# Front and attention joined in one program on one memory map, with the first image's row maxima computed inside the front's steps

**Profile.** One profiled execution on the slowest core, in us unless ns is written; L12 is line 12 of the kernel. 1 busy time (PEld: TensorE's weight loads), 2 busy tenths in 40 slices (PEclk: granted clock), 3 DMA queues, 4 the chain that ended last, 5 costly groups with the idle time before them and its releaser, 6 DMA issues.

```text
span 3652.1 us, 61940 instructions
## 1 busy us (share of the span) xinstructions
PE 3485.5 (95%) x24532; PEld 2908.7 (80%) x24532; DVE 2869.3 (79%) x6559; ACT 973.8 (27%) x1542; POOL 555.3 (15%) x795
## 2 busy tenths in 40 slices
PE   6999679999999999599999999999999999999998
PEld 6999635555555555499999999999999999999996
DVE  7888678888888886377778787788778777778876
ACT  2444316555555556111100110110110010011011
POOL 0000213333333333100000000000000000000002
PEclk9999869999999999699999999999999999999999
DMA  5666544344444440210000000000000000000000
GB/s 200 238 214 216 170 101 91 97 110 97 105 98 103 98 103 28 82 55 8 15 22 8 15 22 8 23 15 22 8 15 22 8 15 23 8 18 20 8 8 22
DMA packets 99506, 231.97 MB, mean 64 GB/s; under 512 B 13392, under 2 KB 53968, under 8 KB 99216
## 3 DMA queue, kind: packets, MB, share of 16 engines
q1 hardware_dynamic: 99216, 228.00, 21.4%
HBM read 153.59 MB, written 74.38 MB: 62 GB/s over the span
## 4 chain that ended last, share of the span: by engine, by line
PE 55%; DVE 3%; issue 1%; ACT 0%; POOL 0%; DMA 0%; POOLq 0%; DVEq 0%
PE c_q_ps L1531 12%; PE c_q_ps L1533 12%; PE c_q_ps L1532 12%; PE c_y_ps L1589 4%; PE c_y_ps L1590 4%; PE c_y_ps L1591 4%; PE c_y_ps L1566 2%; PE c_y_ps L1561 1%; DVE c_h_res L1505 1%; PE c_x_ps L1551 1%; PE c_x_ps L1552 1%; PE c_x_ps L1553 1%; PE c_x_ps L1611 1%; PE c_x_ps L1610 1%; PE c_x_ps L1600 1%
## 5 line engine op out<-in xcount | busy, mean ns | idle before, releaser
L1531 PE MATMUL c_q_ps<-c_p_hi,c_xt_hi 128*128 128x384 f32 x2560 | 888.5, 347 | 8.9 <-DVE c_qkv L1349 4.1
L1533 PE MATMUL c_q_ps<-c_p_hi,c_xt_lo 128*128 128x384 f32 x2560 | 868.8, 339 | 0.0
L1532 PE MATMUL c_q_ps<-c_p_lo,c_xt_hi 128*128 128x384 f32 x2560 | 866.2, 338 | 0.0
L713 DVE TENSOR_REDUCE b_neg_max<-b_mx_ps 128x1 f32<-128x512 f32 (+3 forms) x1536 | 684.7, 483 | 100.9 <-PE b_mx_ps L814 76.5
L680 ACT ACTIVATE b_ex<-b_st_ps 128x1024 f32<-128x1024 f32 (+1 forms) x512 | 496.6, 971 | 422.4 <-PE b_st_ps L834 413.5
L1531 PEld LDWEIGHTS c_q_ps<-c_p_hi,c_xt_hi 128*128 128x128 f32 x2560 | 485.2, 190 | 43.7 <-issue 10.6
L1532 PEld LDWEIGHTS c_q_ps<-c_p_lo,c_xt_hi 128*128 128x128 f32 x2560 | 485.6, 190 | 25.2
L1533 PEld LDWEIGHTS c_q_ps<-c_p_hi,c_xt_lo 128*128 128x128 f32 x2560 | 484.9, 189 | 0.0
L811 PE MATMUL b_mx_ps<-b_ks,b_qs 96*128 96x512 bf16 (+3 forms) x1536 | 424.0, 314 | 63.6 <-DVE b_consts_bf L706 25.1
L1352 DVE SCALAR_TENSOR_TENSOR c_qkv<-c_q_ps,c_w,c_qkv 128x384 f32<-128x384 f32 x600 | 368.5, 616 | 103.8 <-PE c_q_ps L1533 99.8
L1352 DVE SCALAR_TENSOR_TENSOR c_qkv_odd<-c_q_ps,c_w,c_qkv_odd 128x384 f32<-128x384 f32 x525 | 323.6, 616 | 92.7 <-PE c_q_ps L1533 78.8
(11 more groups left out here) (213 smaller groups left out, 5407.4 us busy)
## 6 DMA issues: line engine op xcount, KB each, us to landing
a_x_in<-x_t SPq DMA_DIRECT2D x16, 2048.0 KB, 9.5
s_pieces<-a_pieces SPq DMA_DIRECT2D x16, 1920.0 KB, 6.9
b_qs<-s_pieces SPq DMA_DIRECT2D x64, 240.0 KB
b_ks<-s_pieces SPq DMA_DIRECT2D x64, 240.0 KB
s_h<-a_h SPq DMA_DIRECT2D x16, 640.0 KB, 10.3
s_v<-a_v_out SPq DMA_DIRECT2D x16, 640.0 KB, 7.0
b_qs<-s_pieces SPq DMA_DIRECT2D x64, 160.0 KB
b_ks<-s_pieces SPq DMA_DIRECT2D x64, 160.0 KB
```

Source lines behind the costliest of these rows:

```text
L713: last = nc.vector.tensor_reduce(neg_max[:, g % 2, j, to:to + 1], mx_bank[:, unit % 2, col:col + k1 - k0], AX.X, ALU.max, negate=True)
L1531: nc.tensor.matmul(dst, xt_hi[:, s, c, rows], p_hi[:, c, e], start=(c == 0), stop=False)
L1532: nc.tensor.matmul(dst, xt_hi[:, s, c, rows], p_lo[:, c, e], start=False, stop=False)
L1533: last = nc.tensor.matmul(dst, xt_lo[:, s, c, rows], p_hi[:, c, e], start=False, stop=(c == NC - 1))
```

**Starting point.**

| what | value |
|---|---|
| median of three runs | 3651.44 us |
| the profiled execution's own time, its span | 3653.8 us, 3652.1 us |
| TensorE busy | 3485.5 us, 95% of the span |
| VectorE busy | 2869.3 us, 79% |
| ScalarE busy | 973.8 us, 27% |
| GpSimd busy | 555.3 us, 15% |
| mean granted TensorE clock | 0.971 |
| load of one image's x, store of one image's h, from issue to landing | 9.5 us, 10.3 us |

**Reference program.**

```python
h = einsum('bhid,oi,od->bho', x, weighted_sum, weight)      # x: [16, 512, 256, 4]
h = concatenate([h, txt], axis=1)                           # [16, 640, 256]
h = h + attention(layernorm(h))      # 16 heads of 16, causal, float32; Wq, Wk, Wv, Wo with biases
h = h + experts(layernorm(h))        # 16 routed projections to q, k, v, one attention, 16 output projections
```

**Modification.** The two functions no longer open blocks of their own; one block holds both, and each engine runs the front's instructions and then the attention's. All buffers get fixed addresses on one map, in which front and attention share regions, and one tensor of eight PSUM banks serves both. The tokens and the projections now take turns on a ring of four banks (before: two and three). The high split of x goes from VectorE to ScalarE. The step that held only the maxima of image 0 is gone: its 64 units (16 heads of four) are spread over the token tiles of steps 2 to 14, all on one bank; their loads, cuts, turns and shift rows stand in the front's steps too.

```diff
+RING = (5, 1, 6, 7)
+HEAD_STEPS = [(), (), (0,), (1,), (2,), (3,), (4, 5), (6,), (7,), (8,), (9, 10), (11,), (12,), (13,), (14, 15), ()]
+GROUP_STEPS = [b for g in range(4) for b, heads in enumerate(HEAD_STEPS) if 4 * g + 3 in heads]
+SLOT_STEPS = [1] + [b - 1 for b in GROUP_STEPS[:3]]
+def first_units(b, t):
+    units = [(r, unit) for r in HEAD_STEPS[b] for unit in range(4)] if b >= 0 else []
+    return units[t * len(units) // 4:(t + 1) * len(units) // 4]
...
 # SyncE, front: step(b)
                 if load:
                     sp.wait_ge(x_low, 4 * (b + 2))
                     load_x(sp, b + 3, 1 - s)
+                if b in SLOT_STEPS:
+                    first.slot(0, SLOT_STEPS.index(b))
+                if b - 2 in GROUP_STEPS:
+                    first.maxima(GROUP_STEPS.index(b - 2))
+                if b == B - 2:
+                    first.slot(1, 0)
+                    first.slot(1, 1)
...
                 sp.wait_ge(h_copied, 4 * (b + 1))
                 sp.wait_ge(txt_loaded[s], loads(b, s))
                 sp.dma_start(scratch["h"][b], h[:, s]).then_inc(h_stored, 16)
...
+            def shift_rows(m, slot, n):              # first.maxima(g) is shift_rows(g, g, g % 2)
+                sp.wait_ge(rows_done, m + 1)
+                sp.dma_start(scratch["neg"][slot], max_rows[0:PARTS * GH * NT, n]).then_inc(rows_stored, 16)
+                sp.wait_ge(rows_stored, 16 * (m + 1))
+                sp.dma_start(qs(slot)[ROWS:ROWS + PARTS], ...).then_inc(neg_loaded[slot], 16)
...
 # ScalarE, front: h_out(b, s, more)
                 for t in range(4):
                     act.wait_ge(tok_done, 4 * b + t + 1)
-                    nc.scalar.copy(h[:, s, t, :], tok_ps[:, t % 2, 0:C]).then_inc(h_copied, 1)
+                    nc.scalar.copy(h[:, s, t, :], tok_ps(b, t)).then_inc(h_copied, 1)
+                    if more:
+                        split_high(b + 1, 1 - s, t)
...
 # VectorE, front: step(b, s, ahead)
                 transposed(b)
+                if b == 2:
+                    first.constants()
+                if 2 <= b < 6:
+                    first.ones(b - 2)
+                if b == B - 1:
+                    for slot in range(4, 8):
+                        first.ones(slot)
+                if b - 1 in GROUP_STEPS:
+                    first.turned(GROUP_STEPS.index(b - 1))
                 if ahead >= 1:
                     stats_of(b + 1, 1 - s, NT - 1)
                     for t in range(NT - 2):
                         stats_of(b + 1, 1 - s, t)
+                        for r, unit in first_units(b, t):
+                            first.maxima(r, unit)
                         if ahead >= 2:
-                            split_high(b + 2, s, t)
                             split_low(b + 2, s, t)
...
+                if b in GROUP_STEPS:
+                    first.pieces(GROUP_STEPS.index(b))
...
+            def ones(slot):
+                nc.vector.memset(ks(slot)[ROWS:P], 1.0).then_inc(ones_set, 1)
...
 # TensorE, front: tokens(b, s), tile t
                     last.then_inc(tok_done, 1)
+                    for r, unit in first_units(b - 1, t):
+                        first.rows(r, unit)
...
 # TensorE, rows_of_scores(b, s, r, unit), for image 0 on one bank
+                elif b == 0:
+                    pe.wait_ge(mx_read, n)
+                    if j == 0 and unit == 0:
+                        pe.wait_ge(rows_done, g)
...
 # attention: iterate(eng, step)
-            step(-1, 1, False, True, False)
             step(0, 0, True, True, False)
```

More of the change, by code:

```diff
@@ L28 @@
 BANK = 512
[L31 to L35, removed]
+SLOT_BYTES = 4 * T * 2
+SBUF = 1152
+EVEN_Q = SBUF
+EVEN_K = EVEN_Q + 4 * SLOT_BYTES
+ODD = EVEN_K + 22528
+EX_A = ODD + 8 * SLOT_BYTES
+EX_B = EX_A + 32768
+V_A = EX_B + 30720
+V_B = V_A + 13312
+TURN = V_B + 12288
+HOME = TURN + 20480
+REST = HOME + 10240
+V_RAW = REST + 5120
+SMALL_B = V_RAW + 5120
+SMALL_A = SMALL_B + 11840
@@ new lines, with region, take @@
+SBUF_END = 229344
+RING = (5, 1, 6, 7)
+def region(nc, start, end):
+    at = [start]
+    def take(name, shape, dt=F32):
+        size = 2 if dt == BF16 else 4
+        for n in shape[1:]:
+            size *= n
+        offset = at[0]
+        at[0] = offset + (size + 31) // 32 * 32
+        assert at[0] <= end, (name, at[0], end)
+        return nc.alloc_sbuf_tensor_at(name, shape, dt, offset=offset)
+    return take
+HEAD_STEPS = [(), (), (0,), (1,), (2,), (3,), (4, 5), (6,), (7,), (8,), (9, 10), (11,), (12,), (13,), (14, 15), ()]
@@ new lines, in front_phase @@
+        take = region(nc, V_A, V_B)
+        tok_lo = take("a_tok_lo", [P, KX, C], F32R)
+        xn = take("a_xn", [P, NT, C])
+        take = region(nc, V_B, TURN)
+        qkv_hi = take("a_qkv_hi", [P, 3, NC, C], F32R)
+        qkv_lo = take("a_qkv_lo", [P, 3, NC, C], F32R)
+        take = region(nc, TURN, HOME)
+        v_out = take("a_v_out", [P, 2, NT, C])
+        h = take("a_h", [P, 2, NT, C])
+        take = region(nc, HOME, REST)
+        xt_hi = take("a_xt_hi", [P, NC, T], F32R)
+        xt_lo = take("a_xt_lo", [P, NC, T], F32R)
@@ new lines, in front_phase @@
+        rest = region(nc, REST, V_RAW)("a_rest", [P, 4, HALF])
+        take = region(nc, SMALL_A, SBUF_END)
+        bias_in = take("a_bias_in", [P, 2, NC])
+        bias_qk = take("a_bias_qk", [P, 2, NC])
+        ident = take("a_ident", [P, P])
+        stats = take("a_stats", [P, NT, 6])
+        mean_sum = take("a_mean_sum", [P, NT, 2])
+        mean_diff = take("a_mean_diff", [P, NT, 1])
+        mean = take("a_mean", [P, NT, 1])
+        spread = take("a_spread", [P, NT, 1])
+        var_eps = take("a_var_eps", [P, NT, 1])
@@ L75, in front_phase, with tok_ps, ring_ps @@
+        minus_half = take("a_minus_half", [P, NT, 1])
+        var = take("a_var", [P, NT, 1])
+        rstd = take("a_rstd", [P, NT, 1])
+        TURNS = 4 + 8 + NT
+        def tok_ps(b, t):
+            return bank[:, RING[(4 + TURNS * (b - 1) + t if b else t) % 4], 0:C]
+        xt_ps = bank[:, 2:5].rearrange("p a c -> p (a c)")
+        def ring_ps(b, n):
+            return bank[:, RING[(4 + TURNS * b + (4 if b < B - 1 else 0) + n) % 4]]
         tok_loaded = sem("a_tok_loaded")
@@ L144, in step @@
                     load_x(sp, b + 3, 1 - s)
+                if b == 1:
+                    sp.wait_ge(w_made, 9)
+                    first.output_weights()
+                if b in SLOT_STEPS:
+                    first.slot(0, SLOT_STEPS.index(b))
+                if b == 4:
+                    first.values()
+                if b - 2 in GROUP_STEPS:
+                    first.maxima(GROUP_STEPS.index(b - 2))
+                if b == B - 2:
+                    sp.wait_ge(x_low, 4 * B)
+                    first.slot(1, 0)
+                    first.slot(1, 1)
+                if b == B - 1:
+                    sp.wait_ge(tok_done, 4 * B)
+                    first.slot(1, 2)
                 sp.wait_ge(h_copied, 4 * (b + 1))
@@ L162, in _, with scalar, split_high, h_out @@
                 step(b, b % 2, b + 2 < B, b + 3 < B)
[L163 to L168, removed]
+            sp.wait_ge(ring_v, NT * B)
+            first.residuals()
+            first.maxima(3)
+        def scalar(act, first):
+            def split_high(b, s, t):
+                rows = slice(t * P, (t + 1) * P)
+                if t == 0:
+                    act.wait_ge(x_loaded[s], loads(b, s))
+                nc.scalar.copy(x_hi[:, :, rows], x_in[:, s, :, rows]).then_inc(x_high, 1)
+            def h_out(b, s, more):
                 act.wait_ge(txt_loaded[s], loads(b, s))
@@ L193, in middle @@
                 nc.scalar.copy(piece(s, n, 1), rest[:, n % 4]).then_inc(qk_mid, 1)
-            h_out(0, 0)
+            for t in range(NT - 1):
+                split_high(0, 0, t)
+            h_out(0, 0, True)
             act.wait_ge(w_made, 7)
@@ L205, in _, with vector @@
                 step(b, b % 2, b + 1 < B)
-        @block.vector
-        def _(dve):
+        def vector(dve, first):
             dve.wait_ge(tok_loaded, 16 * 2)
@@ L228, in other_weights @@
                   .then_inc(w_made, 1)
[L230 to L235, removed]
             def split_low(b, s, t):
@@ L308, in step @@
                         stats_of(b + 1, 1 - s, t)
+                        for r, unit in first_units(b, t):
+                            first.maxima(r, unit)
                         if ahead >= 2:
-                            split_high(b + 2, s, t)
                             split_low(b + 2, s, t)
                     stats_of(b + 1, 1 - s, NT - 2)
+                    for r, unit in first_units(b, NT - 2):
+                        first.maxima(r, unit)
                     variance(b + 1)
@@ L336, in _, with tensor @@
             pool.wait_ge(half_set, 1)
-            inverse_root(0)
-            for b in range(1, B):
+            first.clear()
+            for b in range(B):
                 inverse_root(b)
-        @block.tensor
```

(180 more changed lines are left out.)

218 lines of the change are left out of this document (97 added, 121 removed).

**Estimate beforehand.** The prediction took the front to be bound by TensorE and summed 93 - 21 + 8 - 14 - 22 - 6, about 38 us saved, and 3 more at the start: 3610 us, range 3584 to 3632.

**After the run.** New time over old: 0.9893, so faster.

The changed kernel takes 3610.4 us (median of four runs, 3603.31 to 3619.84) against 3650.36 us of the kernel before, run beside it: a ratio of 0.9893, 95% interval 0.9881 to 0.9905. The profiled execution took 3607.97 us, its span is 3606.2 us.

What follows compares the result with a forecast made beforehand.

Steps and rivals of the forecast that it cites:

- The hole: Between front and attention, ScalarE waits 93.36 us before its first exponential; the change should empty this, saving 93 us.
- The units' work on TensorE: First image's maxima, placed in the front's steps: 1.3 us a head at full clock, 21 us added for 16.
- the units' 44 us against the 43 us of the high split of x: VectorE in the front: gets 2.8 us a head, 44 us, and gives up the high split, 43 us: even.
- The wait of a tile's second unit for the one bank: Three steps with two heads: second unit waits for copy, statistic and reduction, about 1.2 us, twelve times, 14 us added.
- What the ring of four banks takes back of TensorE's waiting: In the front, the ring takes back 8 of TensorE's 11.1 us of waiting for the remainders.
- ScalarE's share of the splits at the start: At the start, ScalarE shares the splits: 3 us more saved.
- The loads of txt: In SyncE's order, slot loads and shift rows' round trip delay the next text load: five steps, 3 to 7 us, 22 us.
- The memsets of ones: The ones written in the front's last step: 6 us added.
- The condition for slower: Single bank makes each of the 64 units wait 1.7 us for VectorE: 51 us more, 3702 us; slower given 0.06.

**Why the total came out and half of its terms did not.**

**What the gain is.** In the kernel before, 93 us lie between the front's last copy and the attention's first exponential; this is the hole that the change was to empty. Joined to one program on one map, the kernel loads the attention's first seven slots (queries and keys of four heads each) and the first values during the front. That is the whole gain. With the joining alone, and the first image's maxima in a step of their own, the kernel took 3611.9 us, the same as the full change with 3610.4; with these loads issued behind the front instead, it took 3653.4 us, no less than before. The head start removes two standstills of TensorE. One, 25.1 us, stands before the first maxima: the trace names a cast of constants, but with that cast freed TensorE waited 24.1 us for the first slot. The other, 16.9 us, stands in the midst of the maxima, for shift rows whose store was issued behind loads that took SyncE 57 us to issue, and landed 18.4 us later. All else that came with the joining gave nothing on balance: without the head start the hole was 4.2 us shorter than before, and the front ended 6.3 us later.

**What placing the maxima in the steps gives.** As built, nothing on balance. It removes 49.6 us of maxima behind the front and adds 45.3 us to the front; the 4.3 us left are lost again before the experts start. The order of the units is what costs it: with the two units of a token tile set apart in the steps with two heads, the kernel took 3597.4 us, 14.6 us less than with the joining alone.

**The hole, forecast to be emptied of 93 us: right.** ScalarE's wait went from 93.36 to 0.30 us. But the prediction took the hole for one thing. Its two standstills came free, without any unit being placed; the maxima in it were only moved.

**The units' work on TensorE, forecast at 21 us for 16 heads: right.** A step with one head takes 26.04 us against 24.73 without: 1.31 us a head, 21.0 us for 16. For VectorE the prediction set the units' 44 us against the 43 us of the high split of x, which it gives up: even. Its busy time from 60 to 400 us went from 270.7 to 259.5 us. With the high split back on VectorE the first exponential came 7.1 us later, a sixth of the 43 us, and the time of that kernel, 3619.2 us, is not told apart from the changed kernel's.

**The wait of a tile's second unit for the one bank, forecast at 14 us in the three steps with two heads: right, 17 us.** Above 24.73 us, or 23.70 for the last of them, these three steps take 24.8 us, of which six heads make 7.9. With the two units of a tile set apart they fell by 13.5 us.

**What the ring of four banks takes back of TensorE's waiting (8 us) and ScalarE's share of the splits at the start (3 us): too large.** With nothing placed in them, the 15 steps ahead of the last take 371.2 us for 373.5, and in the changed kernel the first begins 1.0 us earlier: 3.3 us for 11. TensorE's 11.1 us of waiting for the remainders went to 0, and its wait for the normalized tokens from 2.8 to 12.6 us: the ring let TensorE run ahead to the next place where VectorE holds it.

**The loads of txt, which stand behind slot loads and the round trips of the shift rows (stored to DRAM and loaded back) in SyncE's order and were to delay five steps, 22 us in all: wrong.** This step of the sum failed as a mechanism. SyncE did wait for the round trips, 13.8 and 14.4 us in two steps, but nearly all of this time the load of txt had to spare: only one step grew, by 0.5 us (26.57 for 26.04), where VectorE waited 2.1 us for txt. The slot loads lengthened no step.

**The memsets of ones (6 us): too small, 16 us.** Each takes 2.67 us from start to start. The last step, which holds four, grew by 10.4 us, and the four steps with a head and a memset by 6.0 us together, which the sum had left out; 1.3 of these are the constants, prepared in the first of them. Moved from the last step into the attention, the four gave back only 2.6 us at the start of the experts.

So the added costs, forecast at 21 + 14 + 22 + 6 less 8 and 3, were 52 us, and the front's end moved by 51.9 us. That they agree so closely is luck: 21.5 us too much for the loads of txt was met by 7.7 us of savings that did not come, 10.4 us too little for the ones and constants, 3 for the bank and 0.6 for the turns of two groups' maxima, which the sum did not hold. The condition for slower, every unit waiting 1.7 us for VectorE (a sum that leaves out the forecast's own 6 and 3 us), did not hold: the 64 units together waited 19.1 us, 16 times, the second units of a tile 1.3 us at most, and one unit 1.9 us, behind the constants.

**What to carry to other kernels.**

Where two programs follow each other, look first at what the second one must load before its first instruction can run, and at what its queue must issue, and what must land, ahead of the first small store that others wait for. Starting these loads early gave all of the 40 us here; interleaving the arithmetic, most of the work of this change, gave none as it was built. It gave 14.6 us once something was put between two units that share a bank: an added unit costs its work plus the wait for its bank.

**What the runs showed of the hardware that was not expected.**

The cast of 256 constants per partition took 15.51 us in the kernel before, from 438.19 to 453.70 us, while GpSimd's memset of 20480 columns ran from 436.38 to 453.54 us; behind a wait that kept the two apart it took 0.29 us (last line).

```profile
436.38 17.16 POOL L614 MEMSET b_ks<- 32x20480 bf16 x1
438.19 15.51 DVE L706 CAST b_consts_bf<-b_consts 128x256 bf16<-128x256 f32 x1 [11.04 <-DMA b_consts<-consts]
...
438.51 0.29 DVE L707 CAST b_consts_bf<-b_consts 128x256 bf16<-128x256 f32 x1 [11.12 <-DMA b_consts<-consts]
```

The Trainium skill says, on the page "SBUF — State Buffer", section "Who interferes with whom", that a VectorE instruction in a two-port mode and a GpSimd instruction exclude each other for the whole of the one that began first; the trace agrees, as the cast ended 0.16 us behind the memset, but does not show the mode of the cast. It cost nothing all the same, since TensorE waited just as long for its first slot (24.1 us).

VectorE's memset of 2560 bf16 columns starts every 2.67 us, 0.96 columns per ns; its row shows 2.19 us, with 0.48 us idle ahead.

```profile
459.73 2.19 DVE L834 MEMSET b_ks_odd<- 32x2560 bf16 x1 [0.59 <-issue]
462.40 2.19 DVE L834 MEMSET b_ks_odd<- 32x2560 bf16 x1 [0.48 <-issue]
```

The page "VectorE: DVE Perf Modes" of the Trainium skill, section "Zero memsets can be issued as uint32 (trn2)", says that a memset takes a cycle for each element whatever its type; with that page's 0.96 GHz the distance of the starts agrees, and the length of the row alone does not.
